# GpSimd builds the mask and 14 of the 16 weight-vector products; W is loaded behind tiles 14 to 17

## The chip, the cores and the metric

The kernel runs on one core of one Trainium2 chip. The metric is the time of one launch in microseconds (us) of device time. Before the change it is 163.34 us (median of 3 runs, 163.18 to 163.59). The engines are TensorE (PE in the profile; PEld are its weight loads), VectorE (DVE), ScalarE (ACT), GpSimd (POOL) and SyncE (SP). SyncE and ScalarE both issue large loads; a letter q behind an engine's name in the profile means its instruction queue, which also issues the DMAs.

## The reference

Two graph layers on 96 nodes with 1024 features, each with a residual and a layer norm, in fp32:

```python
# layer 0: x: [96, 1024], all w*: [1024, 1024]
q, k, v = x @ wq.T + bq, x @ wk.T + bk, x @ wv.T + bv
q2, k2, v2 = (q @ wiq.T + biq), (k @ wik.T + bik), (v @ wiv.T + biv)   # 16 heads of 64
mask = full((96, 96), -inf); mask[src, dst] = softplus(etw)[edge_type - 1]; # own node: w[3] where empty
attn = softmax(q2 @ k2.T / 8 + mask)            # per head
x = layernorm(x + (attn @ v2) @ wo.T + bo)
# layer 1: W: [1024, 1024], a: [1, 2048]
h = x @ W
al, ar = h @ a[0, :1024], h @ a[0, 1024:]
e = exp(-leaky_relu(al[src] + ar[dst], 0.1))    # summed per pair of nodes
x = layernorm(x + elu((e-weighted sum of h[dst] per src) / (sum of e + eps)))
```

## The kernel before

Seven weight matrices of 4 MB (wq, wk, wiq, wik, wv, wiv, wo) are streamed as 28 tiles of 1 MB, tile 0 to tile 27, four to a matrix. SyncE loads one half of each tile's partitions and ScalarE the other, into six raw buffers. VectorE transposes each tile in two instructions into one of six `wt` buffers (L558), and TensorE multiplies: tiles 0 to 19 by columns (L835), tiles 20 to 23 (wiv) by rows (L849), tiles 24 to 27 (wo) in `project` (L942). The layer-1 matrix W, also 4 MB, goes in four quarters to `gat_w_sb`; `GAT_W_AFTER` (L57) names the tile behind which each quarter stands in both load queues.

Each engine has its own program in a fixed written order; semaphores hold it where data is missing, and whatever stands behind a held instruction waits too. A DMA that an engine issues also takes its turn in that order. What the change and the prediction touch:

- ScalarE evacuates each column tile (`evacuate`, L430), issues the load of the tile six further on behind it, and later does the exponentials of four heads at a time (`exps`, L439), copies transposed probabilities (`evacuate_probsT`, L463) and v2 (`evacuate_v2`, L469) out of PSUM, and sums GpSimd's products along the row (`add_up`, L446). It also copies `edge_cols` (L477) at tile 3, which TensorE waits for behind tile 4.
- VectorE reads, per node pair, the latest edge (`read_latest`, L576), builds the mask (`build_mask`, L579 to L600), adds it to the scores (`mask_scores`, L602), and does eight products of W with the first half of the attention vector a (`products_with_a`, L637), the divisions by the softmax sums (`divide_mix`, L648) and `evacuate_oT` (L654).
- GpSimd does the eight products with the second half of a (L380), with the column sums of W between them (`wsum`, L385). `wa_prod` has two buffers, so product k waits for `add_up` of product k-2.
- TensorE's late chain is: tile 20 (its third and fourth pair of products wait for the evacuations of tiles 18 and 19, L848), tile 21, `transpose_probs((0, 2))`, tile 22, `mix_heads(0)` (waits for `evacuate_probsT((0, 2))` and `evacuate_v2(0)`), tile 23, `project`, `mix_heads(1)` (waits for `evacuate_v2(1)`), the rest of `project`, and then layer 1 from L983 on.

Of the kernel before, what the change touches and what calls it, by code (L numbers as in the profile page):

```python
# [30 lines left out]
def build(nc, x, src, dst, edge_type_5, etw, wq, bq, wk, bk, wv, bv, wiq, biq, wik, bik, wiv, biv, wo, bo,  # L31
# [5 lines left out]
    P = 128  # L37
# [7 lines left out]
    WARM_UP = (8, 4)  # L45
    NEG = -1.0e30
# [10 lines left out]
    GAT_W_AFTER = (15, 17, 19, 21)  # L57
# [5 lines left out]
    HALVED_LOADS = 2  # L63
# [7 lines left out]
    with ctx:  # L71
# [117 lines left out]
        etw_pre, etw_ln, mask_ready = sem("etw_pre"), sem("etw_ln"), sem("mask_ready")  # L189

# [14 lines left out]
        wa_prod_ready, wa1_ready = sem("wa_prod_ready"), sem("wa1_ready")  # L205
# [96 lines left out]
        def _(pool):  # L302
# [28 lines left out]
            link(nc.gpsimd.memset(diag3[:, :], 0.0))  # L331
# [11 lines left out]
            nc.gpsimd.affine_select(out=diag3[:, :], in_=diag3[:, :], compare_op=ALU.not_equal, fill=3.0,  # L343
# [28 lines left out]

            pool.wait_ge(gat_a_in, 16)
# [3 lines left out]
            for k in range(KC):  # L377
                if k >= 2:
                    pool.wait_ge(wa1_ready, k - 1)
                nc.gpsimd.tensor_tensor(wa_prod[:, k % 2, :], w_cols[:, k, :], gat_a_all[:, 1, :], ALU.mult  # L380
                                        ).then_inc(wa_prod_ready, 1)
                if k == 0:
                    continue
                first = w_cols[:, 0, 0:3 * P] if k == 1 else wsum[:, :]
                ins = nc.gpsimd.tensor_tensor(wsum[:, :], first, w_cols[:, k, 0:3 * P], ALU.add)  # L385
# [10 lines left out]
        def _(act):  # L396
# [13 lines left out]
            load(act, 2, ODD_BANDS)  # L410
# [32 lines left out]
            def add_up(k):  # L443

                act.wait_ge(wa_prod_ready, k + 1)
                nc.scalar.activation(wa_prod[:, k % 2, :], wa_prod[:, k % 2, :], ACT.Copy,  # L446
                                     accum_out=wa[:, k, 1:2]).then_inc(wa1_ready, 1)
# [46 lines left out]
            exps(1)
            exps(3)
            for k in range(3):
                add_up(k)
# [34 lines left out]
        def _(dve):  # L532
# [46 lines left out]
            def build_mask():  # L579
# [7 lines left out]
                link(nc.vector.tensor_copy(mask_part[:, :], latest_i[:, :]))

                dve.wait_ge(etw_ln, 1)
                nc.vector.scalar_tensor_tensor(out=etw_soft[:, :], in0=etw_all[:, :], scalar=0.0,  # L590
                                               in1=etw_a[:, :], op0=ALU.max, op1=ALU.add)
                link(nc.vector.tensor_scalar(mask[:, :], latest[:, :], 2.5, NEG, ALU.is_lt, ALU.mult))
                for w in range(4):
                    link(nc.vector.tensor_scalar(weight_term[:, :], mask_part[:, :], float(w),
                                                 etw_soft[:, w:w + 1], ALU.is_equal, ALU.mult))
                    ins = nc.vector.tensor_tensor(mask[:, :], mask[:, :], weight_term[:, :], ALU.add)
                    if w < 3:
                        link(ins)
                    else:
                        ins.then_inc(mask_ready, 1)  # L600
# [31 lines left out]
            def products_with_a(ks):  # L632

                for k in ks:
                    if k:
                        dve.wait_ge(wa_ready, k)
                    nc.vector.scalar_tensor_tensor(  # L637
                        out=junk[:, :], in0=w_cols[:, k, :], scalar=1.0, in1=gat_a_all[:, 0, :],
                        op0=ALU.mult, op1=ALU.mult, accum_out=wa[:, k, 0:1]).then_inc(wa_ready, 1)
# [35 lines left out]
            for tile in range(1, TILES):  # L675
# [118 lines left out]
        def _(pe):  # L794
# [27 lines left out]
            def column_products(tile, rhs):  # L822
# [197 lines left out]
            pe.wait_ge(wa_ready, KC)  # L1020
            pe.wait_ge(wa1_ready, 6)
# [57 lines left out]
```

## Time and profile before

| | |
|---|---|
| median of 3 runs | 163.34 us (163.18 to 163.59) |
| profiled execution, time | 163.01 us |
| profiled execution, span | 161.2 us |
| TensorE busy (matmul / weight load) | 144.9 us, 90% / 134.1 us, 83% |
| VectorE, ScalarE, GpSimd busy | 115.8, 50.9, 62.0 us |
| data moved | 35.68 MB |

The span runs from the first to the last instruction of the profiled execution; the execution's own time is 1.8 us longer. Busy shares are averages over stages that have different limits, so the stages have to be looked at one by one: the loads run until about 110 us, TensorE is without a gap from 17 to 93 us, and layer 1 takes the last 25 us.

### The profile page before, as it was taken

The page shows a single profiled execution, that of the slowest core. Times are in us where ns is not written, and L with a number is a line of the kernel's source. Part 1 is how long each engine was busy: PE and PEld are TensorE (multiplying, and loading weights), DVE is VectorE, ACT ScalarE, POOL GpSimd, SP SyncE. Part 2 cuts the span into 40 slices and gives each one's busy share as a digit, 9 for nine tenths or more (in the row PEclk, how much of TensorE's full clock was granted, in tenths as well). Part 3 has the DMA queues.
Part 4 walks back from the last instruction along what each step waited for, and adds up shares of the span by engine and source line. Part 5 has one row for each costly group of instructions (what it writes and reads, how often), then busy time and mean ns, then how long its engine had stood idle before and what let it go on. Part 6 is the DMA issues. An engine that isn't in the chain of part 4 may idle for free.

```text
span 161.2 us, 3076 instructions
## 1 busy us (share of the span) xinstructions
PE 144.9 (90%) x1171; PEld 134.1 (83%) x1171; DVE 115.8 (72%) x238; ACT 50.9 (32%) x155; POOL 62.0 (38%) x57
## 2 busy tenths in 40 slices
PE   6899899999999999999999983999469999999940
PEld 6699899999999999999999852687469999887730
DVE  0464875899999657698899989709984295584362
ACT  3201112776833601211111114594432520034230
POOL 7971002999320570000000290009999992100000
PEclk9999999999999999999999999599965999999997
DMA  5999999999999999999999999991000000000003
GB/s 110 278 312 337 345 349 346 346 348 346 347 297 324 363 346 346 344 346 345 344 346 346 344 305 287 276 275 47 0 2 0 4 0 0 0 4 0 0 0 98
DMA packets 40223, 35.68 MB, mean 221 GB/s; under 512 B 2808, under 2 KB 39888, under 8 KB 40080
## 3 DMA queue, kind: packets, MB, share of 16 engines
q1 hardware_dynamic: 19936, 17.37, 36.9%
q10 hardware_dynamic: 19712, 16.98, 35.7%
q0 software_dynamic: 560, 1.13, 2.1%
q8 instruction: 9, 0.15, 0.4%
q14 instruction: 6, 0.05, 0.1%
HBM read 35.08 MB, written 0.39 MB: 220 GB/s over the span
## 4 chain that ended last, share of the span: by engine, by line
PE 56%; issue 13%; ACTq 10%; ACT 7%; DMA 6%; POOL 4%; DVE 2%; POOLq 0%; DVEq 0%
PE acc L835 39%; PE misc L942 9%; ACTq L259 7%; DMA raw<-in_L_gnn_wq 6%; ACT probs L439 3%; POOL wa_prod L380 3%; ACTq L269 2%; PE acc L919 2%; ACT wa_prod L446 1%; PE misc L910 1%; PE misc L861 1%; PE acc L987 1%; PE wide L895 1%; PE misc L871 1%; DVE small L619 1%
## 5 line engine op out<-in xcount | busy, mean ns | idle before, releaser
L558 DVE STREAM_TRANSPOSE wt<-raw 128x1024 f32<-128x1024 f32 x56 | 66.0, 1219 | 12.8 <-DMA raw<-in_L_gnn_wq 5.7
L835 PE MATMUL acc<-xT,wt 128*128 128x96 f32 x384 | 45.2, 277 | 1.4 <-DVE wt L558 0.7
L835 PEld LDWEIGHTS acc<-xT,wt 128*128 128x128 f32 x384 | 43.7, 192 | 2.2 <-DVE wt L558 0.9
L380 POOL TENSOR_TENSOR wa_prod<-gat_w_sb,gat_a_all 128x1024 f32<-128x1024 f32 x8 | 21.4, 2677 | 44.7 <-DMA gat_w_sb<-in_L_gnn_W 32.1
L942 PE MATMUL misc<-qT,wt 128*128 128x96 f32 x128 | 17.1, 301 | 1.4 <-issue 1.4
L942 PEld LDWEIGHTS misc<-qT,wt 128*128 128x128 f32 x128 | 16.9, 217 | 1.8 <-issue 1.8
L849 PE MATMUL wide<-wt,vT 128*96 128x256 f32 x64 | 16.1, 407 | 0.5 <-DVE wt L558 0.5
L835 PE MATMUL acc<-kT,wt 128*128 128x96 f32 x128 | 15.1, 276 | 0.0
L835 PEld LDWEIGHTS acc<-kT,wt 128*128 128x128 f32 x128 | 14.6, 192 | 0.0
L849 PEld LDWEIGHTS wide<-wt,vT 128*96 128x96 f32 x64 | 11.0, 178 | 4.3 <-DVE wt L558 0.9
L835 PE MATMUL acc<-qT,wt 128*128 128x96 f32 x128 | 14.5, 276 | 0.0
L835 PEld LDWEIGHTS acc<-qT,wt 128*128 128x128 f32 x128 | 14.4, 192 | 0.1
L446 ACT ACTIVATE wa_prod<-wa_prod 128x1024 f32<-128x1024 f32 x8 | 8.4, 1056 | 15.1 <-POOL wa_prod L380 15.1
L637 DVE SCALAR_TENSOR_TENSOR scratch<-gat_w_sb,gat_a_all 128x1024 f32<-128x1024 f32 x8 | 11.9, 1488 | 0.0
L452 ACT ACTIVATE latest_g<-node_ids,edge_cols 99x96 f32<-99x96 f32 x32 | 9.4, 363 | 5.7 <-issue 5.7
L393 POOL TENSOR_TENSOR small<-small 96x1 f32<-96x1 f32 x2 | 1.1, 565 | 22.4 <-DVE small L623 22.4
L361 POOL TENSOR_SCALAR probs<-probs 99x3072 bf16<-99x3072 bf16 x1 | 8.0, 7962 | 0.1
L369 POOL TENSOR_TENSOR v_mixed<-probsT,edge_work 99x3072 bf16<-99x3072 bf16 x1 | 5.3, 5319 | 6.9 <-ACT probsT L455 6.9
L568 DVE SCALAR_TENSOR_TENSOR scratch<-misc,edge_cols,later 99x99 f32<-99x99 f32 x32 | 7.9, 310 | 0.0
L439 ACT ACTIVATE probs<-probs,small 96x96 f32<-96x96 f32 x16 | 5.8, 367 | 6.4 <-issue 6.4
L385 POOL TENSOR_TENSOR wsum<-wsum,gat_w_sb 128x384 f32<-128x384 f32 x6 | 7.6, 1272 | 0.0
L430 ACT ACTIVATE vT<-acc,biasT 128x96 f32<-128x96 f32 x8 | 2.3, 337 | 15.7 <-issue 12.7
(152 smaller groups left out, 164.8 us busy)
## 6 DMA issues: line engine op xcount, KB each, us to landing
raw<-in_L_gnn_wk SPq DMA_DIRECT2D x8, 256.0 KB, 12.9
raw<-in_L_gnn_wk ACTq DMA_DIRECT2D x8, 256.0 KB, 13.7
raw<-in_L_gnn_wiq SPq DMA_DIRECT2D x8, 256.0 KB, 11.2
raw<-in_L_gnn_wiq ACTq DMA_DIRECT2D x8, 256.0 KB, 11.8
raw<-in_L_gnn_wik SPq DMA_DIRECT2D x8, 256.0 KB, 12.1
raw<-in_L_gnn_wik ACTq DMA_DIRECT2D x8, 256.0 KB, 10.1
gat_w_sb<-in_L_gnn_W SPq DMA_DIRECT2D x8, 256.0 KB, 11.3
raw<-in_L_gnn_wv SPq DMA_DIRECT2D x8, 256.0 KB, 11.3
```

Source lines behind the costliest of these rows:

```text
L259: queue.dma_start(to[:, :, 128 * g:128 * g + 128], rows[:, :, i0:i0 + 128]).then_inc(raw_in[slot], 16)
L361: nc.gpsimd.tensor_scalar(src_hot, src_hot, 0.0, None, ALU.is_equal).then_inc(src_hot_ready, 1)
L380: nc.gpsimd.tensor_tensor(wa_prod[:, k % 2, :], w_cols[:, k, :], gat_a_all[:, 1, :], ALU.mult).then_inc(wa_prod_ready, 1)
L439: nc.scalar.activation(probs[:, hh, :], probs[:, hh, :], ACT.Exp, bias=col(NMAX + 4 * b + slot_of(hh)), accum_out=col(ROWSUM + hh)).then_i ...
L446: nc.scalar.activation(wa_prod[:, k % 2, :], wa_prod[:, k % 2, :], ACT.Copy, accum_out=wa[:, k, 1:2]).then_inc(wa1_ready, 1)
L452: last = nc.scalar.activation(apart[:, j, :], node_ids[:, :], ACT.Square, scale=-1.0, bias=edge_cols[:, 1, EG * g + j:EG * g + j + 1])
L558: nc.vector.transpose(o, i).then_inc(wt_ready, 1)
L568: last = nc.vector.scalar_tensor_tensor(out=junk[0:EP, at + j * EP:at + (j + 1) * EP], in0=misc[g % 4][0:EP, j * EP:(j + 1) * EP], scalar= ...
L637: nc.vector.scalar_tensor_tensor(out=junk[:, :], in0=w_cols[:, k, :], scalar=1.0, in1=gat_a_all[:, 0, :], op0=ALU.mult, op1=ALU.mult, accu ...
L835: last = nc.tensor.matmul(acc[turn % 2][:, j * N:(j + 1) * N], wt[:, slot, k * TR + j * P:k * TR + (j + 1) * P], rhs[:, k, :], start=(k == ...
L849: last = nc.tensor.matmul(wide[t // 2][0:N, (t % 2) * TR:(t % 2 + 1) * TR], vT[:, k, :], wt[:, slot, k * TR:(k + 1) * TR], start=(i == 0), ...
L942: last = nc.tensor.matmul(misc[2 + t // 2][:, i * N:(i + 1) * N], wt[:, tile % NWT, at:at + P], oT[:, k, :], start=(i == 0 and k == 0), st ...
```

## The change

The quarters of W move up to tiles 14, 15, 16 and 17. ScalarE's loads stand where a table says. VectorE stops after the integer part of the mask (`gather_latest`); GpSimd does the rest, then 14 products, then all column sums. VectorE keeps the products of k = 6 and 7 with the first half of a. Its divisions move behind tiles 24 to 27. Tile 2 is loaded in halves, and the bias transposes stand half a tile earlier on TensorE.

```diff
-    GAT_W_AFTER = (15, 17, 19, 21)
+    GAT_W_AFTER = (14, 15, 16, 17)
-    HALVED_LOADS = 2
+    HALVED_LOADS = 3
+    LOADS_AT = {0: (6,), 1: (7,), 2: (8,), 3: (9, 10), 4: (11,), 5: (12,), 6: (13,), 7: (14,), 9: (15,), ...
+    POOL_SIDES = [(k, side) for k in range(6) for side in range(2)] + [(6, 1), (7, 1)]
@@ gpsimd
+            pool.wait_ge(etw_ln, 1)
+            link(nc.gpsimd.tensor_scalar(etw_soft[:, :], etw_all[:, :], 0.0, None, ALU.max))
+            link(nc.gpsimd.tensor_tensor(etw_soft[:, :], etw_soft[:, :], etw_a[:, :], ALU.add))
+            pool.wait_ge(latest_ready, 1)
+            nc.gpsimd.tensor_scalar(mask[:, :], latest[:, :], 2.5, NEG, ALU.is_lt, ALU.mult)
+            for w in range(4):
+                link(nc.gpsimd.tensor_scalar(weight_term[:, :], mask_part[:, :], float(w),
+                                             etw_soft[:, w:w + 1], ALU.is_equal, ALU.mult))
+                ins = nc.gpsimd.tensor_tensor(mask[:, :], mask[:, :], weight_term[:, :], ALU.add)
...
-            for k in range(KC):
-                if k >= 2:
-                    pool.wait_ge(wa1_ready, k - 1)
-                nc.gpsimd.tensor_tensor(wa_prod[:, k % 2, :], w_cols[:, k, :], gat_a_all[:, 1, :], ALU.mult
+            for turn, (k, side) in enumerate(POOL_SIDES):
+                if turn >= 2:
+                    pool.wait_ge(wa_ready, turn - 1)
+                nc.gpsimd.tensor_tensor(wa_prod[:, turn % 2, :], w_cols[:, k, :], gat_a_all[:, side, :], ALU.mult
...
@@ scalar
             for tile in range(T_WIV):
                 evacuate(tile, tile)
-                load(act, tile + 6, ODD_BANDS)
+                for later_tile in LOADS_AT.get(tile, ()):
+                    load(act, later_tile, ODD_BANDS)
...
+                if tile == 17:
+                    add_up((0,))
+                if tile == 18:
+                    exps(0)
+                    add_up((1,))
...
@@ vector
-                if 14 <= tile < 18:
-                    read_latest(2 * (tile - 14))
-                    read_latest(2 * (tile - 14) + 1)
+                if tile in (15, 16):
+                    read_latest(2 * (tile - 15))
+                    read_latest(2 * (tile - 15) + 1)
                 if tile == 17:
+                    for g in range(4, 8):
+                        read_latest(g)
...
-                    build_mask()
+                    gather_latest()
+                if tile == 19:
                     dve.wait_ge(mask_ready, 1)
-                if tile == 19:
                     mask_scores(0)
...
@@ tensor
-                        if tile == 1 and j == 1 and k == 0:
+                        if tile == 1 and j == 0 and k == KC // 2:
                             transpose_biases()
```

ScalarE before, from the evacuation of tile 17 to the load of tile 26 (`vT` is an evacuation, `acc1` and `acc0` the banks of odd and even tiles, `wiv` and `wo` loads of tiles 20 to 23 and 24 to 27, `probs` four exponentials):

```order
L430 ACTIVATE vT<-acc1,biasT 128x96 x2
L262 DMA raw<-in_L0_gnn_wiv 32x8x256 x2
L430 ACTIVATE vT<-acc0,biasT 128x96 x2
L259 DMA raw<-in_L0_gnn_wo 32x8x128 x4
L430 ACTIVATE vT<-acc1,biasT 128x96 x2
L259 DMA raw<-in_L0_gnn_wo 32x8x128 x4
L439 ACTIVATE probs,small<-probs,small 96x96 x4
L259 DMA raw<-in_L0_gnn_wo 32x8x128 x4
```

The same place now, from the evacuation of tile 17 to the load of tile 25 (`wa_prod` is an `add_up`):

```order
L448 ACTIVATE vT<-acc1,biasT 128x96 x2
L268 DMA raw<-in_L0_gnn_wiv 32x8x256 x2
L466 ACTIVATE wa_prod,gat_w_sb<-wa_prod 128x1024
L448 ACTIVATE vT<-acc0,biasT 128x96 x2
L265 DMA raw<-in_L0_gnn_wo 32x8x128 x4
L457 ACTIVATE probs,small<-probs,small 96x96 x4
L466 ACTIVATE wa_prod,gat_w_sb<-wa_prod 128x1024
L448 ACTIVATE vT<-acc1,biasT 128x96 x2
L457 ACTIVATE probs,small<-probs,small 96x96 x4
L265 DMA raw<-in_L0_gnn_wo 32x8x128 x4
```

The first `add_up` now stands ahead of the evacuation of tile 18, the second ahead of that of tile 19. Further down, `add_up(2)`, `exps(1)`, `add_up(3)`, `exps(3)`, the load of tile 26 and `add_up(4)` come ahead of `evacuate_probsT((0, 2))` and `evacuate_v2(0)`, which before stood behind two `exps` and two loads.

GpSimd before, behind its part of the edge masks (`v2_mixed` is `dst_val`; the rest goes on in turn):

```order
L369 TENSOR_TENSOR v2_mixed<-probsT,edge_work 99x3072
L380 TENSOR_TENSOR wa_prod<-gat_w_sb,gat_a_all 128x1024 x2
L385 TENSOR_TENSOR wsum<-gat_w_sb 128x384
L380 TENSOR_TENSOR wa_prod<-gat_w_sb,gat_a_all 128x1024
L385 TENSOR_TENSOR wsum<-wsum,gat_w_sb 128x384
```

and now, from the last of the mask's four pairs of scaling and addition (ahead of it stand three such pairs and the scaling of `latest`):

```order
L385 TENSOR_SCALAR weight_term<-mask_part,etw_soft 96x96
L387 TENSOR_TENSOR mask<-mask,weight_term 96x96
L400 TENSOR_TENSOR wa_prod<-gat_w_sb,gat_a_all 128x1024 x14
L402 TENSOR_TENSOR wsum<-gat_w_sb 128x384
L404 TENSOR_TENSOR wsum<-wsum,gat_w_sb 128x384 x6
```

The nine operations of the mask came from VectorE and stand ahead of the first product; the column sums stand behind the last.

## Rows read from the trace of the kernel before

**Rows 1.** The page, 40 equal slices of 4.03 us: bytes moved, GB/s.
```profile
GB/s 110 278 312 337 345 349 346 346 348 346 347 297 324 363 346 346 344 346 345 344 346 346 344 305 287 276 275 47 0 2 0 4 0 0 0 4 0 0 0 98
```

**Rows 2.** Windows: from:to, length, busy of PE, PEld, DVE, ACT, POOL, granted clock, DMA.
```profile
98.00:101.00 3.00, 0.43 (x3) 0.12 (x1) 3.00 (x5) 0.80 (x5) 0.00 (x0) 1.00 1.22 287
101.00:105.00 4.00, 3.86 (x12) 2.56 (x12) 2.94 (x5) 2.06 (x9) 0.00 (x0) 0.57 1.22 275
118.00:126.00 8.00, 7.88 (x45) 7.88 (x46) 4.01 (x6) 2.37 (x5) 7.76 (x6) 0.57 0.01 3
```

**Rows 3.** Timeline of PE: start, length, line, tiles; in brackets the idle time before.
```profile
82.76 7.38 PE L835 MATMUL acc<-xT,wt 128*128 128x96 f32 x64
106.83 1.50 PE L919 MATMUL acc<-v_mixed,probsT 96*96 96x64 f32 x16
109.92 0.83 PE L954 MATMUL misc<-ident,probs 96*96 96x96 f32 x8
118.12 2.56 PE L919 MATMUL acc<-v_mixed,probsT 96*96 96x64 f32 x16 [1.92 <-ACT v_mixed L469]
127.60 8.20 PE L942 MATMUL misc<-qT,wt 128*128 128x96 f32 x72
```

**Rows 4.** The page's groups, ScalarE's `add_up` and exponentials: busy, mean ns.
```profile
L446 ACT ACTIVATE wa_prod<-wa_prod 128x1024 f32<-128x1024 f32 x8 | 8.4, 1056 | 15.1 <-POOL wa_prod L380 15.1
L439 ACT ACTIVATE probs<-probs,small 96x96 f32<-96x96 f32 x16 | 5.8, 367 | 6.4 <-issue 6.4
```

**Rows 5.** Chain that ended last (start, length, what), and ScalarE's loads of wo.
```profile
86.61 0.57 ACT vT L430 x2
103.68 0.86 ACT probsT L463 x2
104.55 0.49 ACT v_mixed L469
...
L259 ACTq DMA_DIRECT2D raw<-in_L_gnn_wo x16: 318/936/2314, 86.6 to 102.8; - x16
```

**Rows 6.** Timelines of PE and ACT, 16 to 29 us.
```profile
16.90 7.36 PE L835 MATMUL acc<-xT,wt 128*128 128x96 f32 x64 [0.68 <-ACT qT L430]
28.45 0.57 PE L861 MATMUL misc<-keys_bf,own_weight 64*99 64x99 bf16 x8
...
25.31 1.39 ACTq L262 DMA_DIRECT2D raw<-in_L_gnn_wiq  x1
26.74 0.28 ACT L477 ACTIVATE edge_cols<-misc 99x128 f32<-99x128 f32 x1 [1.88 <-issue]
```

**Rows 7.** Timeline of DVE, 67 to 97 us.
```profile
67.20 2.37 DVE L558 STREAM_TRANSPOSE wt<-raw 128x1024 f32<-128x1024 f32 x2 [0.74 <-DMA raw<-in_L_gnn_wv]
69.50 0.98 DVE L576 TENSOR_REDUCE latest_g<-misc 96x96 f32<-96x384 f32 x2
74.73 1.48 DVE L582 TENSOR_REDUCE latest<-latest_g 96x96 f32<-96x768 f32 x1
79.64 0.25 DVE L596 TENSOR_TENSOR mask<-mask,weight_term 96x96 f32<-96x96 f32 x1
94.69 2.37 DVE L558 STREAM_TRANSPOSE wt<-raw 128x1024 f32<-128x1024 f32 x2 [0.66 <-DMA raw<-in_L_gnn_wiv]
```

**Rows 8.** Timeline of POOL, and of DVE at the end of the projections.
```profile
27.18 0.34 POOL L353 TENSOR_SCALAR edge_work<-edge_cols 99x32 f32<-99x32 f32 x1 [12.38 <-ACT edge_cols L477]
27.61 0.25 POOL L355 TENSOR_TENSOR edge_work<-edge_work,edge_cols 99x32 f32<-99x32 f32 x1
91.68 4.32 POOL L380 TENSOR_TENSOR wa_prod<-gat_w_sb,gat_a_all 128x1024 f32<-128x1024 f32 x2 [32.08 <-DMA gat_w_sb<-in_L_gnn_W]
95.95 0.87 POOL L385 TENSOR_TENSOR wsum<-gat_w_sb 128x384 f32<-128x384 f32 x1
116.37 2.07 POOL L385 TENSOR_TENSOR wsum<-wsum,gat_w_sb 128x384 f32<-128x384 f32 x1
...
129.80 3.25 DVE L637 SCALAR_TENSOR_TENSOR scratch<-gat_w_sb,gat_a_all 128x1024 f32<-128x1024 f32 x1
```

More of the change, by code:

```diff
@@ L189, in build @@
         etw_pre, etw_ln, mask_ready = sem("etw_pre"), sem("etw_ln"), sem("mask_ready")
+        latest_ready = sem("latest_ready")
         scores_psum, masked_ready, probs_ready, probsT_psum, probsT_ready = (
@@ L376, in _ @@
                 pool.wait_ge(gat_w_in[g], 64)
-            for k in range(KC):
-                if k >= 2:
-                    pool.wait_ge(wa1_ready, k - 1)
-                nc.gpsimd.tensor_tensor(wa_prod[:, k % 2, :], w_cols[:, k, :], gat_a_all[:, 1, :], ALU.mult
+            for turn, (k, side) in enumerate(POOL_SIDES):
+                if turn >= 2:
+                    pool.wait_ge(wa_ready, turn - 1)
+                nc.gpsimd.tensor_tensor(wa_prod[:, turn % 2, :], w_cols[:, k, :], gat_a_all[:, side, :], ALU.mult
                                         ).then_inc(wa_prod_ready, 1)
[L382 to L385, printed above, removed]
+            link(nc.gpsimd.tensor_tensor(wsum[:, :], w_cols[:, 0, 0:3 * P], w_cols[:, 1, 0:3 * P], ALU.add))
+            for k in range(2, KC):
+                ins = nc.gpsimd.tensor_tensor(wsum[:, :], wsum[:, :], w_cols[:, k, 0:3 * P], ALU.add)
                 if k < KC - 1:
@@ L409, in _ @@
                     load_half(act, tile, j, ODD_BANDS)
-            load(act, 2, ODD_BANDS)
             for g in range(2):
@@ L441, in exps, with add_up @@
                                          accum_out=col(ROWSUM + hh)).then_inc(probs_ready, 1)
[L443 to L447, printed above, removed]
+            def add_up(turns):
+                for turn in turns:
+                    k, side = POOL_SIDES[turn]
+                    act.wait_ge(wa_prod_ready, turn + 1)
+                    nc.scalar.activation(wa_prod[:, turn % 2, :], wa_prod[:, turn % 2, :], ACT.Copy,
+                                         accum_out=wa[:, k, side:side + 1]).then_inc(wa_ready, 1)
             def place_dst(g):
@@ L487, in _ @@
                     nc.scalar.activation(etw_a[:, :], etw_a[:, :], ACT.Ln, bias=1.0).then_inc(etw_ln, 1)
-            exps(0)
+                if tile == 17:
[3 more added lines that the diff above has]
+                    add_up((1,))
+            exps(2)
+            load(act, T_WO + 1, ODD_BANDS)
+            add_up((2,))
+            exps(1)
+            add_up((3,))
+            exps(3)
             load(act, T_WO + 2, ODD_BANDS)
-            exps(2)
-            load(act, T_WO + 3, ODD_BANDS)
+            add_up((4,))
             evacuate_probsT((0, 2))
             evacuate_v2(0)
[L494 to L497, printed above, removed]
+            load(act, T_WO + 3, ODD_BANDS)
+            add_up((5, 6, 7))
             evacuate_probsT((1, 3))
-            add_up(3)
+            add_up((8,))
             evacuate_v2(1)
-            for k in range(4, KC):
-                add_up(k)
+            add_up(range(9, POOL_TURNS))
             act.wait_ge(mean_psum, 1)
@@ L583, in build_mask @@
                                              AX.X, ALU.max))
-                link(nc.vector.tensor_tensor(latest[:, :], latest[:, :], diag3[:, :], ALU.max))
                 link(nc.vector.tensor_copy(latest_i[:, :], latest[:, :]))
                 link(nc.vector.tensor_single_scalar(latest_i[:, :], latest_i[:, :], 3, op=ALU.bitwise_and))
[L587 to L600, printed above, removed]
+                nc.vector.tensor_copy(mask_part[:, :], latest_i[:, :]).then_inc(latest_ready, 1)
             def mask_scores(b):
@@ L632, in products_with_a @@
             def products_with_a(ks):
[L634 to L636 removed]
+                dve.wait_ge(gat_a_in, 16)
+                for g in range(4):
+                    dve.wait_ge(gat_w_in[g], 64)
+                for i, k in enumerate(ks):
+                    if i:
+                        dve.wait_ge(wa_dve_ready, i)
                     nc.vector.scalar_tensor_tensor(
                         out=junk[:, :], in0=w_cols[:, k, :], scalar=1.0, in1=gat_a_all[:, 0, :],
[L639 removed]
+                        op0=ALU.mult, op1=ALU.mult, accum_out=wa[:, k, 0:1]).then_inc(wa_dve_ready, 1)
             def divide_mix(g):
```

50 lines of the change are left out of this document (23 added, 27 removed).

## The prediction

> **What bounds the kernel now.** I read the windows first, then TensorE's timeline, the chain of waits, and then the timelines of the engines that TensorE waits for. Up to 93 us TensorE has no gap worth the name, and the loads run beside it at 344 to 348 GB/s, except two slices at 297 and 324 GB/s around 44 to 52 us [rows 1]: there is little to win there. The time is lost between 98 and 126 us. TensorE is busy 0.43 of the 3 us from 98 [rows 2], and it waits 1.92 us ahead of 118.12 [rows 3]; after each gap its granted clock falls to the lower of its two levels, 1.2 instead of 2.4 GHz [rows 2]. What that costs is the missing clock times the length: 0.43 x 4.0 = 1.7 us after the first gap and 0.43 x 8.0 = 3.4 us after the second. The second gap ends with ScalarE's copy of v2, which stands behind an `add_up` that waits for GpSimd. `mix_heads(0)` starts at 106.83 and `mix_heads(1)` at 118.12, the projections end at 127.60 + 8.20 = 135.8 [rows 3]. Layer 1 behind them (25.4 us of the span) is not touched, so I carry the change up to 135.8 and add nothing after it.
>
> **Start of the program.** Tile 2 in halves lets TensorE start it without the wait of 0.68 us at 16.9 [rows 6]. But at tile 3 ScalarE now issues the loads of tiles 9 and 10 ahead of `edge_cols`. The second DMA of tile 9 took 1.39 us there, since the queue was full; two more at that price put `edge_cols` from 27.0 to about 29.8, and TensorE, which waits for it behind tile 4, goes on at 29.9 instead of 28.45 [rows 6]. Net it is 1.4 us late (bounds: 0.7 early if the two cost nothing, 1.6 late). This is not on the path later, because what follows waits for others anyway; if that cover were gone it would cost its 1.4 us.
>
> **W earlier.** A tile takes (94.69 - 67.20) / 9 = 3.05 us of DMA: between the arrivals of tile 16 and tile 22 lie six tiles and three quarters of W [rows 7]. Tile 17 had one quarter ahead of it and now has three, tile 18 four instead of two. With three more megabytes between tile 16's old place and tile 17's new one, tile 17 arrives at 67.2 + 9.15 = 76.35, or 0.8 us sooner if the earlier issues fill the two weak slices ((49 + 22) GB/s x 4.03 us = 0.29 MB) [rows 1]. I take 75.5. From tile 22 on nothing moves.
>
> **Mask.** All of VectorE's mask work stands behind tile 17 now: two transposes 2.37, four `read_latest` at 0.49, the reduction over nine instead of eight groups 1.48 x 9/8 = 1.66, and five operations on 96x96 (count, absent, three conversions) at 0.25 [rows 7]. 75.5 + 2.4 + 2.0 + 1.6 + 1.2 = 82.7 for `latest_ready`. Before, the whole mask was done at 79.64 + 0.25 = 79.9 [rows 7]. Then come GpSimd's nine operations on 96 columns. A two-input one costs 0.25 at 32 columns and 0.87 at 384, so 0.36 at 96 [rows 8]; a scaling costs 0.34 at 32 columns [rows 8]; no row has one at this width, I take 0.45, which is 0.34 and the same slope of 0.11, and 0.09 for each of 8 hand-overs (27.61 - 27.18 - 0.34). 4 x 0.36 + 5 x 0.45 + 0.7 = 4.4 us. Bounds: 3.1 us if each costs VectorE's 0.26 [rows 7], and 9.6 us if each is stretched by the factor that the 384-wide sum shows beside a VectorE product, 2.07 / 0.87 = 2.4 [rows 8]. I stay near the undisturbed rows, because beside the mask VectorE does transposes, and two GpSimd products beside transposes took 4.32 together, 2.16 each [rows 8]. The Trainium skill, GPSIMD Engine Reference, section Specifications, says that GpSimd shares its SBUF interfaces with VectorE and is disturbed by instructions with two SBUF inputs or in a two-port mode. By that rule six of the eight disturbing VectorE products go away here, which the trace supports for the products (2.07 against 0.87); whether the scores' additions disturb it, no run here shows. So mask at 87.1, first product at 89.2, its `add_up` (1.1 [rows 4]) at 90.3.
>
> **ScalarE's chain.** This is the term that decides. `add_up` of product 0 stands ahead of the evacuation of tile 18, so everything behind it starts at 90.3. Up to the copy of v2's first half there are: two evacuations at 0.57 and the copies 0.86 + 0.49 [rows 5]; four `exps` of 4 x 0.367 plus 0.07 = 1.54 and four more `add_up`s at 1.1 [rows 4]; and 12 DMA issues. These took 0.32 at least and 0.94 in the middle [rows 5]. In the changed order the queue has had time to drain while ScalarE waited for GpSimd, so I take 0.4 (12 of them 4.8 us; bounds 3.8 and 11.3). Sum: 1.1 + 1.35 + 6.2 + 4.4 + 4.8 = 17.9, so `mix_heads(0)` at 108.2, against 106.83 before. GpSimd's later products (2.1 each) keep ahead of their `add_up`s.
>
> TensorE gets there earlier: tile 18 at 82.76 + 1.4, each tile 3.6 (7.38 for two, less the overlap) [rows 3], tile 20 at 91.4. Its fourth pair waits for the evacuation of tile 19, at 90.3 + 1.1 + 1.6 + 1.5 + 1.1 = 95.6. Then 0.9 for that pair, tile 21, 0.8 of transposes, tile 22: done at 104.5, and 3.7 us of waiting. So two gaps as before, 1.5 and 3.7 us.
>
> **From mix to mix.** TensorE's work from `mix_heads(0)` to `mix_heads(1)` is at full clock 1.5 + 1.9 + 0.8 + 0.4 + 1.9 + 1.9 = 8.4 us [rows 3]: mix, half a tile of 16 products, eight transposes, four transposes (half of that), half a tile (each half of 3.6, and 0.1 for the start), the first eight products of `project` (8.20 / 72 x 16 = 1.8, rounded up for the start). Behind a gap of 3.7 us I expect the lower clock again and take 2.5 us for it, the middle of the 1.7 and 3.4 above; bounds 0 and 3.4. `mix_heads(1)` at 108.2 + 10.9 = 119.1. ScalarE's own way there (one load, four `add_up`s, one wait of 2.1 for a product, two copies) is 1.6 + 4.4 + 2.1 + 1.4 = 9.5, and lies beside it. Before, the stretch took 11.3.
>
> **The rest of the projections.** Before, 118.12 to 135.8 = 17.7 us, of which 3.4 were the lower clock. After: 1.5 for the mix, 8.20 / 72 x 40 = 4.6, transposes 0.3, and 8.0 = 14.4. VectorE does its two remaining products back to back beside GpSimd's; one such took 3.25 [rows 8], and `evacuate_oT(1)` stands behind them: 0.3 us of waiting. End at 119.1 + 14.7 = 133.8 against 135.8.
>
> GpSimd's last product ends near 127 and its seven sums (0.95 each) 6.7 later; the first is needed at 133.8, the second some 6 us after that. They are covered; without that cover a late product would stall layer 1 one to one.
>
> **Sum.** 1.4 us later at `mix_heads(0)`, 0.4 us won up to `mix_heads(1)`, 3.0 won behind it: 2.0 us. 161.2 - 2.0 = 159.2 of span, and with the 1.8 us around it 161.0 for the profiled execution. That one lay 0.33 below the median, so 161.3.
>
> **Rivals.**
> - *The mask is in time.* With 3.1 us for the mask and 0.32 per issue, ScalarE's chain ends 1.3 + 1.0 us earlier, and TensorE's gap shrinks to 1.4 us; that is about half of the 2.6 us idle behind which the clock fell after 98 [rows 2]. Without a lower clock the gain is 2.0 + 2.3 + 2.5 = 6.8, with 1.7 us of it 5.1: about 157.4. For it speaks that nothing wide runs on VectorE beside the mask; against it that tile 17 comes later than before. Chance 0.18.
> - *Slower: product 0 comes too late for ScalarE.* One mechanism: evacuations 18 and 19, all four `exps` and both copies stand behind `add_up`s, so each microsecond that the mask or product 0 is late goes straight to the end. From 2.0 us on (mask 6.4 instead of 4.4) the kernel is slower. With the mask half way to its upper bound, 7.6 us, it is 161.3 + 3.2 = 164.5. For it speaks the stretched row of 2.07; against it the two products beside transposes. Chance 0.20.
> - *No change.* The lower clock holds longer, 3.4 us, and the issues cost 0.5 each: 0.9 + 1.2 us of the 2.0 go. 163.3. Chance 0.10.
>
> **How the numbers follow.** The forecast has 0.52, with a range of its own from 159.3 to 163.0. About 0.3% (0.5 us) is what a measurement of this kernel can tell from no change. Faster: 0.18 and 0.47 of the forecast, 0.65. Same: 0.10 and 0.03, 0.13. Slower: 0.20 and 0.02, 0.22. The range goes from the middle of the first rival to the middle of the second: 157.0 to 164.6.
>
> **What would show it.** `edge_cols` near 30 us and a TensorE gap of some 2 us before it; tile 17 transposed from about 75.5; the mask's last addition on GpSimd ending at 86 to 88; 14 products of 2.0 to 2.2 us with only the ones beside VectorE's two products longer; evacuation 18 directly behind the first `add_up` at about 90; `mix_heads(0)` near 108 and `mix_heads(1)` near 119; a fall of the clock once or twice behind 95 us. I am wrong if `mix_heads(0)` starts when tile 22 ends (ScalarE is then not the limit), if the mask takes over 6.4 us, or if layer 1 no longer takes 25.4 us.

## The result, and the profile after

The changed kernel takes 153.62 us (median of 4, 153.31 to 156.59) against 163.26 us for the kernel before: a ratio of 0.9404, interval 0.9374 to 0.9435. The forecast was 161.3 us with a range from 157.0 to 164.6: the sign was right, the gain was 9.6 us instead of 2. Both kernels have longer and shorter executions: in the later rounds 7 of 49 of the kernel before took 159.3 to 160.4 us and the others 161.8 to 164.3, so that between the shortest of either the gain is some 6 us. The profiled execution took 153.31 us, its span is 151.6 (before 161.2).

TensorE's timeline, which answers to [rows 3] (line 842 was 835, 926 was 919, 949 was 942; 994 is the first line of layer 1):

```profile
29.63 0.57 PE L868 MATMUL misc<-keys_bf,own_weight 64*99 64x99 bf16 x8 [1.70 <-ACT edge_cols L498]
83.94 7.38 PE L842 MATMUL acc<-xT,wt 128*128 128x96 f32 x64
102.18 1.50 PE L926 MATMUL acc<-v_mixed,probsT 96*96 96x64 f32 x16
109.64 2.02 PE L949 MATMUL misc<-qT,wt 128*128 128x96 f32 x16 [1.38 <-DVE qT L670]
111.51 1.50 PE L926 MATMUL acc<-v_mixed,probsT 96*96 96x64 f32 x16
125.96 1.24 PE L994 MATMUL acc<-gat_w_sb,vT 128*96 128x256 f32 x5
```

`mix_heads(0)` stands at 102.18 instead of 106.83, directly behind tile 22: TensorE is the limit there, not ScalarE. From mix to mix it takes 9.33 us (11.29 before), from `mix_heads(1)` to layer 1 14.45 (17.5), and layer 1 takes 25.6 as it did. So of the 9.6 us, 4.65 are won up to `mix_heads(0)`, 1.96 up to `mix_heads(1)` and 3.07 behind it. Two gaps are left, 1.70 and 1.38 us. The windows that answer to [rows 2] show no fall of the clock (last columns: granted clock, DMA share, GB/s):

```profile
98.00:101.00 3.00, 3.00 (x21) 2.40 (x19) 3.00 (x4) 3.00 (x14) 2.23 (x2) 1.00 1.23 278
101.00:105.00 4.00, 4.00 (x30) 3.35 (x29) 3.97 (x6) 3.22 (x7) 3.90 (x2) 1.00 1.21 271
111.00:119.00 8.00, 7.99 (x76) 7.82 (x76) 6.47 (x8) 3.45 (x6) 8.00 (x4) 1.00 0.01 2
```

ScalarE's timeline, which answers to [rows 5]; ACTq is the same engine's issuing of DMAs. (The copy of `edge_cols`, for [rows 6], starts at 29.30.)

```profile
88.36 1.06 ACT L466 ACTIVATE wa_prod<-wa_prod 128x1024 f32<-128x1024 f32 x1 [5.85 <-POOL wa_prod L400]
88.37 1.32 ACTq L265 DMA_DIRECT2D raw<-in_L_gnn_wo  x3
89.41 0.55 ACT L448 ACTIVATE vT<-acc,biasT 128x96 f32<-128x96 f32 x2
89.72 0.47 ACTq L265 DMA_DIRECT2D raw<-in_L_gnn_wo  x1
90.24 0.37 ACT L457 ACTIVATE probs<-probs,small 96x96 f32<-96x96 f32 x1 [0.28 <-issue]
...
101.34 0.58 ACT L489 ACTIVATE v_mixed<-wide 96x512 f32<-96x512 f32 x1
```

Three issues of tile 24's load run from 88.37 on, while `add_up` still has a microsecond to go, and even ahead of the evacuation (L448) that stands before them in the program. So an issue does not take its turn among the ACTIVATEs, as the section on the kernel before has it: it can start while the ACTIVATEs ahead of it still run. These three delay nothing. The fourth, at 89.72, holds the first `exps` up by 0.28 us, and that is all that the 12 issues up to the copy of v2 cost ScalarE, though they took 6.3 us together.

In the kernel before, three issues of the same load took 4.71 us, and the evacuation of tile 19 behind them waited 4.55 us for them, as these two rows of its timeline show; that is how I read a queue without room:

```profile
86.97 4.71 ACTq L259 DMA_DIRECT2D raw<-in_L_gnn_wo  x3
...
91.73 0.34 ACT L430 ACTIVATE vT<-acc,biasT 128x96 f32<-128x96 f32 x1 [4.55 <-issue]
```

No view shows how full a queue is, but two other readings can be left out. The load's first issue, which stands behind the wait for its buffer, took 0.32 us, so the buffer was free. And in the changed kernel the three issues took 0.44 us each while SyncE was issuing from 83.6 to 100.3 almost without a pause, so it is not the other engine's issues that hold them.

The timelines of DVE and POOL, which answer to [rows 7] and [rows 8]:

```profile
73.91 2.37 DVE L585 STREAM_TRANSPOSE wt<-raw 128x1024 f32<-128x1024 f32 x2 [2.70 <-DMA raw<-in_L_gnn_wv]
109.07 0.52 DVE L670 TENSOR_TENSOR qT<-misc,biasT 128x384 f32<-128x384 f32 x1
```

```profile
80.97 0.54 POOL L383 TENSOR_SCALAR mask<-latest 96x96 f32<-96x96 f32 x1 [14.33 <-DVE mask_part L613]
81.59 0.61 POOL L385 TENSOR_SCALAR weight_term<-mask_part,etw_soft 96x96 f32<-96x96 f32 x1
85.81 0.38 POOL L387 TENSOR_TENSOR mask<-mask,weight_term 96x96 f32<-96x96 f32 x1
86.33 6.27 POOL L400 TENSOR_TENSOR wa_prod<-gat_w_sb,gat_a_all 128x1024 f32<-128x1024 f32 x3
```

Tile 17 is there at 73.9, the mask takes 81.0 to 86.2, product 0 ends at 88.36 (where `add_up` starts), and `evacuate_oT(0)` ("oT" from here on), on VectorE at 109.07, stands behind the transposes of tile 26. The page's groups, which answer to [rows 4], of GpSimd's products and `add_up`:

```profile
L400 POOL TENSOR_TENSOR wa_prod<-gat_w_sb,gat_a_all 128x1024 f32<-128x1024 f32 x14 | 32.2, 2324 | 2.0 <-ACT wa_prod L466 1.8
L466 ACT ACTIVATE wa_prod<-wa_prod 128x1024 f32<-128x1024 f32 x14 | 14.7, 1054 | 13.9 <-POOL wa_prod L400 13.8
```

### The profile page after: what moved, and what is told of

It reads as the page before. It is cut to its first block, busy times and chain, and to the rows that moved or that the text cites. A ratio compares the mean times of both kernels' runs of the same rounds, so it can differ in the third digit from the quotient of the medians.

```text
span 151.6 us, 3079 instructions
## 1 busy us (share of the span) xinstructions
PE 138.8 (92%) x1171; PEld 129.6 (85%) x1171; DVE 106.2 (70%) x215; ACT 57.1 (38%) x167; POOL 75.7 (50%) x74
## 4 chain that ended last, share of the span: by engine, by line
PE 34%; DMA 22%; issue 13%; ACTq 9%; DVE 8%; ACT 6%; POOL 5%; POOLq 0%; DVEq 0%
PE acc L842 19%; PE misc L949 10%; DMA raw<-in_L_gnn_wk 10%; DMA raw<-in_L_gnn_wv 7%; DMA raw<-in_L_gnn_wo 6%; ACTq L275 4%; DVE wt L585 3%; ACTq L268 3%; ACT probs L457 3%; POOL weight_term L385 2%; ACT wa_prod L466 2%; ACTq L265 2%; PE misc L868 1%; POOL wa_prod L400 1%; DVE latest_g L603 1%
## 5 line engine op out<-in xcount | busy, mean ns | idle before, releaser
L400 POOL TENSOR_TENSOR wa_prod<-gat_w_sb,gat_a_all 128x1024 f32<-128x1024 f32 x14 | 32.2, 2324 | 2.0 <-ACT wa_prod L466 1.8
L466 ACT ACTIVATE wa_prod<-wa_prod 128x1024 f32<-128x1024 f32 x14 | 14.7, 1054 | 13.9 <-POOL wa_prod L400 13.8
L949 PE MATMUL misc<-qT,wt 128*128 128x96 f32 x128 | 15.1, 276 | 1.4 <-DVE qT L670 1.4
L949 PEld LDWEIGHTS misc<-qT,wt 128*128 128x128 f32 x128 | 14.6, 192 | 2.0 <-DVE qT L670 2.0
L856 PE MATMUL wide<-wt,vT 128*96 128x256 f32 x64 | 14.5, 380 | 0.0
L856 PEld LDWEIGHTS wide<-wt,vT 128*96 128x96 f32 x64 | 10.1, 163 | 3.0
L383 POOL TENSOR_SCALAR mask<-latest 96x96 f32<-96x96 f32 x1 | 0.5, 540 | 14.3 <-DVE mask_part L613 14.3
L680 DVE SCALAR_TENSOR_TENSOR vT<-misc,biasT,xT 128x96 f32<-128x96 f32 x8 | 2.0, 310 | 6.5 <-PE misc L949 6.5
## 6 DMA issues: line engine op xcount, KB each, us to landing
raw<-in_L_gnn_wk ACTq DMA_DIRECT2D x8, 256.0 KB, 13.8
gat_w_sb<-in_L_gnn_W ACTq DMA_DIRECT2D x8, 256.0 KB, 12.8
```

The lines of the kernel that those rows point to most:

```text
L400: nc.gpsimd.tensor_tensor(wa_prod[:, turn % 2, :], w_cols[:, k, :], gat_a_all[:, side, :], ALU.mult).then_inc(wa_prod_ready, 1)
L466: nc.scalar.activation(wa_prod[:, turn % 2, :], wa_prod[:, turn % 2, :], ACT.Copy, accum_out=wa[:, k, side:side + 1]).then_inc(wa_ready, 1)
L856: last = nc.tensor.matmul(wide[t // 2][0:N, (t % 2) * TR:(t % 2 + 1) * TR], vT[:, k, :], wt[:, slot, k * TR:(k + 1) * TR], start=(i == 0), ...
L949: last = nc.tensor.matmul(misc[2 + t // 2][:, i * N:(i + 1) * N], wt[:, tile % NWT, at:at + P], oT[:, k, :], start=(i == 0 and k == 0), st ...
```

## The experiments

Theory A: ScalarE's loads cost nothing while the queue has room, because they are issued beside running ACTIVATEs; the gain is that exps and copies no longer stand behind issues held up by a full queue (first gap, ahead of `mix_heads(0)`), and that products and divisions no longer stand in the way of `mix_heads(1)` (second gap). The rivals: the loads don't matter (B), the mask's move is the gain (D). In the e-series the kernel after is edited, in b1 the kernel before.

**e1: ScalarE's last four loads wait for the ACTIVATEs ahead of them.** (The first wait stands ahead of tile 24's load.)

```diff
                 evacuate(tile, tile)
+                if tile == 18:
+                    act.wait_ge(acc_read, 19)
...
+            act.wait_ge(probs_ready, 8)
             load(act, T_WO + 1, ODD_BANDS)
...
+            act.wait_ge(probs_ready, 16)
             load(act, T_WO + 2, ODD_BANDS)
...
+            act.wait_ge(wide_read, 1)
             load(act, T_WO + 3, ODD_BANDS)
```

> The changed kernel, but ScalarE issues each of its last four loads (tiles 24 to 27, four DMAs each) only when the ACTIVATEs ahead of it are done. Theory A: the 16 issues cost nothing in the changed kernel because they run beside ACTIVATEs; made serial, the first three loads put 1.8 + 2.7 + 2.4 us on ScalarE's way (their rows in the changed kernel), so the copy of v2's first half ends near 108 instead of 101.9, mix_heads(0) starts near 108, TensorE waits 4 to 6 us ahead of it and perhaps its clock falls: 158 to 161 us. Theory B: the issues were no part of ScalarE's way, which has slack (ScalarE waits for GpSimd's products anyway): mix_heads(0) stays within 1 us of 102.2 and the time at 153 to 154.5.

161.77 us (10 runs), 0.8 us above A's range. ScalarE:

```profile
90.89 0.55 ACT L448 ACTIVATE vT<-acc,biasT 128x96 f32<-128x96 f32 x2
97.86 1.82 ACTq L265 DMA_DIRECT2D raw<-in_L_gnn_wo  x4
99.73 1.06 ACT L466 ACTIVATE wa_prod<-wa_prod 128x1024 f32<-128x1024 f32 x1 [1.90 <-issue]
108.86 0.59 ACT L489 ACTIVATE v_mixed<-wide 96x512 f32<-96x512 f32 x1
```

and TensorE, with the window behind its gap:

```profile
109.59 2.79 PE L931 MATMUL acc<-v_mixed,probsT 96*96 96x64 f32 x16 [4.46 <-ACT v_mixed L489]
```

```profile
110.00:115.00 5.00, 5.00 (x22) 4.14 (x22) 2.59 (x5) 2.22 (x5) 3.06 (x3) 0.50 0.40 108
```

Each load of four issues now adds its own 1.8 to 2.3 us. From the first `add_up` to the copy of v2 it is 18.6 us instead of 12.5, TensorE waits 4.46 us and its clock falls to the lower level: nearly the course that the prediction gave the changed kernel. That the time, too, is only 0.5 us from the forecast is in part chance: in this profiled execution the clock also fell behind the gap at 29.6 (0.66 in the window from 30 to 35), and the first `add_up` came 1.5 us later than in the changed kernel. The longer chain is theory A.

**e5: loads 25 to 27 ahead of and behind `exps(2)`, where the kernel before had them.**

```diff
+            load(act, T_WO + 1, ODD_BANDS)
+            load(act, T_WO + 2, ODD_BANDS)
             exps(2)
-            load(act, T_WO + 1, ODD_BANDS)
+            load(act, T_WO + 3, ODD_BANDS)
...
-            load(act, T_WO + 2, ODD_BANDS)
...
-            load(act, T_WO + 3, ODD_BANDS)
```

> The changed kernel, but loads 25, 26 and 27 stand where the kernel before had them: all three around the evacuation of tile 19 and exps(2), ahead of everything else. Theory A (what delayed ScalarE before was issues held up by a queue that was full): exps(2) to the copy of v2 come 3 to 6 us later, since load 26 and 27 find the queue full behind load 25; mix_heads(0) near 105 to 108, time 156 to 160. Theory B (the place of the loads does nothing; mask and products make the gain): mix_heads(0) within 0.5 us of 102.2 and 153 to 154.5.

162.73 us: slower than expected, the whole gain is gone. ScalarE, and TensorE's wait:

```profile
95.02 3.35 ACTq L265 DMA_DIRECT2D raw<-in_L_gnn_wo  x4
98.41 0.37 ACT L457 ACTIVATE probs<-probs,small 96x96 f32<-96x96 f32 x1 [4.75 <-issue]
102.34 1.06 ACT L466 ACTIVATE wa_prod<-wa_prod 128x1024 f32<-128x1024 f32 x1 [2.39 <-issue]
```

```profile
109.81 2.79 PE L926 MATMUL acc<-v_mixed,probsT 96*96 96x64 f32 x16 [6.05 <-ACT v_mixed L489]
```

The same issues in another order hold ScalarE up for 4.75 + 2.39 us, and TensorE for 6.05.

**b1: the kernel before, with loads 25 to 27 moved alone** (load 25 stood behind the evacuation of tile 19).

```diff
-                load(act, tile + 6, ODD_BANDS)
+                if tile < 19:
+                    load(act, tile + 6, ODD_BANDS)
...
             exps(0)
-            load(act, T_WO + 2, ODD_BANDS)
             exps(2)
-            load(act, T_WO + 3, ODD_BANDS)
+            load(act, T_WO + 1, ODD_BANDS)
             evacuate_probsT((0, 2))
             evacuate_v2(0)
+            load(act, T_WO + 2, ODD_BANDS)
             exps(1)
+            load(act, T_WO + 3, ODD_BANDS)
             exps(3)
```

> The kernel before with one edit: ScalarE's loads 25, 26, 27 behind exps(0) and exps(2), behind the copy of v2's first half, and between exps(1) and exps(3). Theory A: ScalarE's wait of 4 us ahead of exps(0) and of 2.4 ahead of exps(2) goes, TensorE's gap of 2.57 us behind 98 goes and with it 1.7 us of low clock; mix_heads(0) 2.5 to 4.5 us sooner (102.5 to 104.5); the second gap, which comes from GpSimd's and VectorE's products, stays at 1.5 to 3.3 us: 159 to 161 us. Theory B: products and mask are the limit, nothing moves behind mix_heads(0): 162.5 to 164. Theory C: the later issues make tiles 25 to 27 arrive later and TensorE waits for them: over 164.

159.71 us, ratio to before 0.9803 (0.9754 to 0.9852). The time alone settles little, since the shortest executions of the kernel before take about as long; the trace shows more.

```profile
101.71 1.50 PE L921 MATMUL acc<-v_mixed,probsT 96*96 96x64 f32 x16
110.62 2.09 PE L944 MATMUL misc<-qT,wt 128*128 128x96 f32 x16 [2.81 <-issue]
114.54 2.82 PE L921 MATMUL acc<-v_mixed,probsT 96*96 96x64 f32 x16 [1.84 <-ACT v_mixed L469]
```

`mix_heads(0)` is 5.1 us sooner, more than I expected and as early as in the changed kernel: the first gap came from the loads' places alone. But 12.8 us lie between the mixes now; the second gap takes part of it back.

**e3: products and divisions divided as before (GpSimd 8, VectorE 8 among tiles 22 to 27).**

```diff
-    POOL_TURNS = 14
+    POOL_TURNS = 8
...
+    POOL_SIDES = [(k, 1) for k in range(8)]
...
+                if tile == 22:
+                    products_with_a((0,))
+                if tile == 23:
+                    products_with_a((1,))
...
```

> The changed kernel with products and divisions divided as before: GpSimd 8 products, VectorE 8, at the places among tiles 22 to 27 that the kernel before had. Theory A (two separate gains: the loads' place makes the first gap go, the products and divisions the second): mix_heads(0) stays at 102 to 102.5; between the two mixes VectorE's products of 1.5 to 2.9 us stand ahead of the division, of oT and of the last transposes, so TensorE waits 3 to 5 us there, with or without its lower clock: 156.5 to 160 us. Theory B (VectorE has room once GpSimd has only 8 products): no wait, 153 to 154.5.

160.85 us (159.12, 159.30, 162.40 and 162.65): the median is 0.85 us above A's range, two of the four runs lie in it. VectorE's work among tiles 24 to 27, the divisions and both oT are in the order of the kernel before too. TensorE, VectorE and the window behind the gap:

```profile
114.12 2.80 PE L955 MATMUL misc<-qT,wt 128*128 128x96 f32 x16 [2.52 <-DVE qT L668]
```

```profile
109.14 2.19 DVE L651 SCALAR_TENSOR_TENSOR scratch<-gat_w_sb,gat_a_all 128x1024 f32<-128x1024 f32 x1
113.55 0.51 DVE L668 TENSOR_TENSOR qT<-misc,biasT 128x384 f32<-128x384 f32 x1
```

```profile
115.00:120.00 5.00, 5.00 (x31) 5.00 (x30) 4.97 (x8) 0.00 (x0) 4.63 (x4) 0.52 0.00 0
```

A product of 2.19 us and a tile's transposes stand ahead of oT; TensorE waits 2.52 us, and its clock falls with it. (This profiled execution, of 162.40 us, was also late ahead of tile 18, by 3.2 us that the edit does not reach; only what lies behind is read.)

This is not the wait that the kernel before had. There the second gap has two parts, 1.40 us ahead of 114.21, which the prediction does not name, and the 1.92 us ahead of 118.12 of [rows 3]. Both end with a copy of ScalarE's, the first with that of the probabilities, which `project` waits for too:

```profile
113.27 0.84 ACT L463 ACTIVATE probsT<-misc 96x384 f32<-96x384 f32 x2
114.21 2.00 PE L942 MATMUL misc<-qT,wt 128*128 128x96 f32 x16 [1.40 <-issue]
```

These copies stand behind `add_up`s that wait for GpSimd. In the changed kernel they end at 107.5 and 109.2, before TensorE needs them. So e3 shows that eight products on VectorE cost a gap of their own; what took ScalarE's waits away (W's place, the column sums behind the products, or the new places of the `add_up`s) was not tried singly and stays open.

**e4: W behind tiles 15, 17, 19 and 21** (`GAT_W_AFTER` as before).

> The changed kernel with W behind tiles 15, 17, 19 and 21, as before. Theory A: tile 17 comes sooner and so does the mask, but the last quarter of W lands near 91.5, GpSimd starts product 0 there instead of at 86.3, and ScalarE's evacuation of tile 18, all exps and the copies stand behind its add_up: mix_heads(0) 4 to 6 us later, with a gap of TensorE as long and a fall of its clock: 158 to 161 us. Theory B (W's place is not what the order leans on, the products catch up): mix_heads(0) within 1 us of 102.2, 153 to 154.5.

163.2 us, more than expected. ScalarE, GpSimd and TensorE:

```profile
80.67 2.88 ACTq L283 DMA_DIRECT2D gat_w_sb<-in_L_gnn_W  x2
...
98.21 0.55 ACT L448 ACTIVATE vT<-acc,biasT 128x96 f32<-128x96 f32 x2
```

```profile
95.12 6.27 POOL L400 TENSOR_TENSOR wa_prod<-gat_w_sb,gat_a_all 128x1024 f32<-128x1024 f32 x3 [10.40 <-DMA gat_w_sb<-in_L_gnn_W]
```

```profile
98.91 1.99 PE L856 MATMUL wide<-wt,vT 128*96 128x256 f32 x4 [5.54 <-DVE wt L585]
```

W's last quarter came later (95.1) than in the kernel before (91.7), because `LOADS_AT` has tile 21's load, and with it this quarter, behind the evacuation of tile 16: ScalarE issued its half at 80.67, against 77.19 behind tile 15 in the kernel before. Product 0 waits for the quarter, the first `add_up` for product 0, the evacuation of tile 18 (98.21) for the `add_up`, and TensorE's tile 20 for the evacuation. (The last row names VectorE's transposes, but those of tile 20 were done at 91.3.) `mix_heads(0)` stands at 113.11. So W's early place is a condition of the new order; what it would do alone in the old order was not tried.

**e2: the mask back on VectorE, behind the gathering** (the nine operations as the kernel before had them, GpSimd's left out).

> The changed kernel with the mask's additions back on VectorE, behind the gathering. Theory A (GpSimd's mask only moves work off an engine that is not the limit there): the mask is done near 83.3 instead of 86.2 and the first product 3 us sooner, but the transposes of tiles 18 and 19 come 2.5 us later, so TensorE starts tile 18 about 1 us later and stays 0.5 to 1 us behind up to mix_heads(0): 153.5 to 155 us. Theory D (moving the mask off VectorE is the main gain): tiles 18 to 22 are each late by the 2.5 us and this stays to the end: 156 us or more.

155.55 us (154.30 to 156.52), the profiled execution 154.30, 1.0 us above that of the changed kernel: within A's range, and its median 0.5 above it. `mix_heads(0)` stands at 103.47. The mask's move is worth 1 to 2 us, not the gain (against D).

**e6 and e7: the two gaps that are left.** e6 puts ScalarE's load of tile 10 one tile later (`3: (9,), 4: (10, 11)` in `LOADS_AT`); e7 puts `evacuate_oT(0)` ahead of tile 26's transposes and `evacuate_oT(1)` between VectorE's two products.

> The changed kernel with ScalarE's load of tile 10 behind the evacuation of tile 4 instead of tile 3, so that edge_cols stands behind one load fewer. Both theories: edge_cols near 27 instead of 29.3 and TensorE's gap there 0 to 0.5 instead of 1.7 us. Theory A: TensorE is busy without a gap from 30 to 107 us, so it comes 1.2 to 1.7 us earlier to tile 18, but ScalarE's chain starts with product 0, which waits for tile 17's transfer and the mask and does not move; mix_heads(0) gains 0.2 to 0.5 us and the kernel stays at 152.9 to 153.7. Theory B: TensorE alone sets mix_heads(0), and the 1.2 to 1.7 us come through: 151.8 to 152.5.

> The changed kernel with evacuate_oT(0) ahead of the transposes of tile 26, and evacuate_oT(1) between VectorE's two products. Theory A: TensorE's gap of 1.38 us behind tile 23 goes, mix_heads(1) starts near 110.1 instead of 111.5 and the projections end 1 to 1.5 us sooner: 151.9 to 152.7. Theory B: the gap only moves, because the transposes of tiles 26 and 27 come later or v2's second half is not there: 153.2 to 154.

e6: 153.25 us, as A said. The gap at 29.6 is gone and tile 18 starts 1.5 us sooner, but `mix_heads(0)` only 0.1: ScalarE waits for product 0, and TensorE for ScalarE.

```profile
82.44 7.38 PE L842 MATMUL acc<-xT,wt 128*128 128x96 f32 x64
93.30 4.56 PE L856 MATMUL wide<-wt,vT 128*96 128x256 f32 x20 [0.59 <-ACT vT L448]
102.08 1.54 PE L926 MATMUL acc<-v_mixed,probsT 96*96 96x64 f32 x16
```

e7: 152.83 us (152.08 to 155.30), 0.1 above A's range. The gap of 1.38 us is gone, and the profiled execution ends 1.2 us sooner, as A said.

**e8: e6 and e7 together. e9: also `add_up` of product 0 behind exps(0), with the later ones one place down, and `divide_mix(0)` ahead of tile 25's transposes.** The changed kernel ran once more beside them.

> The changed kernel once more, beside the next two on the same chip: 153.0 to 153.8 us.

> The edits of e6 and e7 together. Theory A (mix_heads(0) is set by ScalarE's chain from product 0 on, so the earlier start of e6 stays lost and only e7's gap counts): as e7, 151.8 to 152.6 us. Theory B (the two add up once the later gap is gone): 150.3 to 151.3.

> As e8, but add_up of product 0 stands behind exps(0) instead of ahead of the evacuation of tile 18, every later add_up one place down, and divide_mix(0) ahead of the transposes of tile 25. Theory A: ScalarE no longer waits for product 0, its chain to the copy of v2 ends near 99.7 instead of 101.9, TensorE sets mix_heads(0) and comes there near 101, and the earlier start counts: 1 to 1.5 us below e8, 150.3 to 151.5 us. Theory C: the transfers of tiles 26 and 27 or VectorE's transposes of tile 22 are late next: within 0.5 us of e8.

e8: 151.27 us (151.02 to 152.97), the best version. The time is in B's range: the gap of oT is gone, `mix_heads(0)` stands at 101.70, 0.5 us sooner than in the changed kernel, and layer 1 starts at 123.68 (e7 124.67). But the trace has A's mechanism, with `mix_heads(0)` as far behind the first `add_up` as ever: 13.7 us here, in e6 and in e7, 13.8 in the changed kernel. What came sooner is product 0:

```profile
87.98 1.06 ACT L466 ACTIVATE wa_prod<-wa_prod 128x1024 f32<-128x1024 f32 x1 [7.05 <-POOL wa_prod L400]
```

That is 0.4 us before the changed kernel's and 0.9 before e7's. Product 0 follows tile 17, whose transposes start at 73.9 in the changed kernel, and at 74.3 and 74.4 in e5 and e7, which are the same up to there. So it is not shown that the 0.5 us come from e6's edit.

e9: 152.14 us, slower than either theory had it. `mix_heads(0)` gains 0.1 us on e8 (101.60). ScalarE's load of tile 24 now comes earlier, and its issues take longer (2.48 us for three, against 1.32 in the changed kernel). At the end layer 1 waits for the last `add_up`: GpSimd's products run late, since product 2 waited 1.93 us for the `add_up` of product 0, which e9 itself had put later.

```profile
86.66 2.48 ACTq L265 DMA_DIRECT2D raw<-in_L_gnn_wo  x3
89.19 0.37 ACT L457 ACTIVATE probs<-probs,small 96x96 f32<-96x96 f32 x1 [2.32 <-issue]
```

```profile
124.48 1.94 PE L992 MATMUL acc<-gat_w_sb,vT 128*96 128x256 f32 x8 [0.72 <-ACT wa_prod L466]
```

The wait for product 0 seems to have given the queue the time to drain. The changed kernel itself had a median of 156.17 us in these eight runs (152.61 to 160.14), against an expected 153.0 to 153.8; its profiled execution of 160.14 shows one reason, below.

## Why the prediction was right or wrong

**The step that failed is ScalarE's chain: its term "12 of them 4.8 us".** I put the issues one behind the other with the ACTIVATEs. They run beside them, and held ScalarE up by 0.28 us in all. From the end of the first `add_up` to the copy of v2 it took 12.5 us instead of 17.9: 4.5 of the difference are the issues, the rest was rounded up over exps, `add_up`s and evacuations. The durations of the issues were nearly right (0.47 in the middle, 0.4 taken); their place beside the ACTIVATEs was not. e1 builds the chain that I had in mind, and takes 18.6 us for it. So `mix_heads(0)` starts when tile 22 ends, which the prediction had named as a sign of being wrong. The trace of before could have told it: the first issue of wo, at 86.6, starts together with an evacuation, which it does not delay [rows 5].

The Trainium skill, Advanced Engine Details and Errata, section Sequencer Loop, says that engine instructions go into a queue and that others can be read and queued while a control instruction runs in the sequencer; whether a DMA issue is such an instruction, the section does not say. The trace agrees with the queue at 88.37, where issues run while ACTIVATEs ahead of them are still to be done. That ACTIVATEs behind an issue could start meanwhile, no run here shows: in e5 they start when the issues end (98.37, and 98.41 for the first).

**Up to `mix_heads(0)`** this gives 6.0 us less than forecast (102.18 for 108.2): 5.4 of the chain, 0.9 of an earlier first `add_up` (89.4 for 90.3), less 0.3 because TensorE is the limit at the end. The 0.9 is itself a difference: tile 17 came 1.6 us sooner than worked out (73.9 for 75.5) and the mask took 5.2 us for 4.4. A scaling on GpSimd takes 0.54 to 0.61 us for the 0.45 that I took, an addition 0.38 for 0.36. The Trainium skill, GPSIMD Engine Reference, section Engine selection, calls one-input operations there roughly line-rate and two-input ones about twice as slow as on VectorE. At these 96 columns the trace does not agree: the scaling, which has two operations in one, takes more than twice the 0.20 to 0.27 us of the same operations on VectorE in e2, and the two-input addition 1.5 times the 0.26 us there.

**From mix to mix** it was 9.3 us for 10.9. The 2.5 us of lower clock did not come, since the gap of 3.7 us behind which I expected it did not; against that stands a gap that I had not seen, 1.38 us: `evacuate_oT(0)` now stands behind tile 26's transposes, and those waited for their transfer. e7 removes it.

**Right** were `edge_cols` (29.3 for "near 30") with TensorE's wait there, layer 1 (25.6 for 25.4), the rest of the projections (14.45 for 14.7) and the cover of the early lateness (e6: no gain from removing it). The products took 2.3 us in the mean, for 2.0 to 2.2. The rival with the mask in time had the right direction for the wrong reason: it wanted a mask of 3.1 us, and it took 5.2. The slower rival rested on the same chain; e4 shows that it is real, with product 0 at 95.1 instead of 86.3. (Half way from 4.4 us to its upper bound of 9.6 the mask would be at 7.0, not 7.6, and that rival at 163.9, not 164.5; nothing above hangs on it.)

**Where the 9.6 us come from** is shown by stages of the trace, above; by experiments it is shown by parts, not as a sum: the loads' places alone bring 3.2 us by the medians (b1); taking back the loads, W's place, or products and divisions costs 9.1, 9.6 and 7.2 us by the medians (e5, e4, e3; 5.6 by the two shorter runs of e3), and the mask 1.9 (e2). The first three make far more than 9.6 together, since each puts a wait of its own, and the lower clock with it, in front of TensorE. How much of the early issues' room comes from `LOADS_AT` among tiles 3 to 18 alone was not tried.

## What to carry to other kernels

Price a DMA issue on a computing engine by where it can run. In these runs 12 issues cost 0.28 us together when the queue had room and enough instructions stood ahead of them to run beside; about 0.5 us each when the engine had to be done first (e1); and the whole of their waiting time, for everything behind them, when the queue seems to have been full (e5). So put issues behind long instructions, and behind the instructions that another engine waits for. An engine that waits early may be what keeps its queue drained: before that wait is removed, look at what will then be issued sooner.

## What the runs showed of the hardware

The clock fell behind some gaps and not behind others of the same length. In the profiled execution of 153.31 us TensorE had gaps of 1.70 and 1.38 us, and the granted clock of the windows behind them stayed at 1.00. In the one of 160.14 us the same program had the following:

```profile
30.08 0.57 PE L868 MATMUL misc<-keys_bf,own_weight 64*99 64x99 bf16 x8 [1.72 <-ACT edge_cols L498]
111.87 2.67 PE L949 MATMUL misc<-qT,wt 128*128 128x96 f32 x16 [1.63 <-DVE qT L670]
```

```profile
30.00:35.00 5.00, 4.92 (x33) 4.86 (x34) 5.00 (x20) 2.26 (x8) 4.65 (x4) 0.66 1.11 345
115.00:120.00 5.00, 5.00 (x28) 5.00 (x28) 2.88 (x5) 2.30 (x4) 5.00 (x3) 0.50 0.00 0
```

Seven profiled executions have the gap ahead of 30 us, at 1.46 to 1.72 us. In the window from 30 to 35 behind it the granted clock was 1.00 in four of them (the changed kernel, e2, e4, e5) and 0.50 to 0.66 in three (the changed kernel again, e1, e3). So a gap of this length can have a price that a single profile need not show. In e8, which has neither gap, all six runs lay between 151.0 and 153.0 us; six runs are few to show that the price is gone.
